# Splitting the first two loads over two queues, folding before the rotary products, and fifteen zero products at the start

### Which function is being tuned?

```python
mod = (_silu(L0_c) @ L0_wmod).reshape(L0_c.shape[0], 6, 1, -1)
sa, ca, ga, sb, cb, gb = (mod[:, 0], ..., mod[:, 5])
h = _layernorm(x, axis=-1) * (1 + ca) + sa
# attention on h
q = rmsnorm(h @ wq_a.T, q_a_ln_w) @ wq_b.T         # split into q_nope (128) and q_pe (64) for each head
ckv = h @ wkv_a.T
kv = rmsnorm(ckv[..., :KV_LORA], kv_a_ln_w)
k_pe = ckv[..., KV_LORA:][:, None, :, :]
q_pe, k_pe = apply_rope(q_pe, cos, sin), apply_rope(k_pe, cos, sin)
q_abs = jnp.einsum('bhsd,hdc->bhsc', q_nope, q_absorb)
scores = (q_abs . kv + q_pe . k_pe) * SCALE        # then mask, softmax, values, wo
x = x + ga * attention
x = x + gb * experts(_layernorm(x) * (1 + cb) + sb)
```

### Which lines change?

Four things change. The transfers of `wmod_a` and `w_in` are cut in two by partitions; the upper halves go over ScalarE's queue, ahead of the identity. `kab` and the first half of `wqn` are issued ahead of `wqp1`, `wqp2` and the rope table. TensorE folds the first 8 heads ahead of the rotary products, and VectorE's and GpSimd's programs are put in an order to suit. Fifteen zero products are made at the start, where ten were.

```diff
 # SyncE
-            sp.dma_start(wmod_a[:], wmod_a_d).then_inc(ld["mod_a"], 16)
-            sp.dma_start(w_in[:], w_in_d).then_inc(ld["win"], 16)
+            sp.dma_start(wmod_a[0:P // 2], wmod_a_d[0:P // 2]).then_inc(ld["mod_a"], 16)
+            sp.dma_start(w_in[0:P // 2], w_in_d[0:P // 2]).then_inc(ld["win"], 16)
...
+            sp.dma_start(kab[:], kab_d).then_inc(ld["kab"], 16)
+            folding_weights(0)
             sp.dma_start(wqp1[:], wqp1_d).then_inc(ld["wqp"], 16)
             for g in range(2):
                 sp.dma_start(wqp2[QL2 * g:QL2 * (g + 1), :], wqp2_d[:, g * BANK:(g + 1) * BANK]).then_inc(ld["wqp"], 16)
             sp.dma_start(rope_s[:], rope_d).then_inc(ld["rope"], 16)
-            sp.dma_start(kab[:], kab_d).then_inc(ld["kab"], 16)
-            folding_weights(0)
             folding_weights(1)
 # ScalarE
             act.dma_start(small[:], small_d).then_inc(ld["small"], 16)
+            act.dma_start(wmod_a[P // 2:], wmod_a_d[P // 2:]).then_inc(ld["mod_a"], 16)
+            act.dma_start(w_in[P // 2:], w_in_d[P // 2:]).then_inc(ld["win"], 16)
             act.dma_start(ident_s[:], ident_d).then_inc(ld["ident"], 16)
 # VectorE
             key_squares(0)
+            key_squares(1)
+            take_a2(0)
+            key_latents(0)
+            key_latents(1)
             dve.wait_ge(ld["rope"], 16)
             rotary_keys(0)
-            key_squares(1)
-            key_latents(0)
+            rotary_keys(1)
             rotary_products(0)
-            take_a2(0)
             rotary_products(1)
-            rotary_keys(1)
-            key_latents(1)
             take_a2(1)
 # GpSimd
+            latent_factor(0)
+            latent_factor(1)
             pool.wait_ge(ld["rope"], 16)
             rotary_keys(0)
-            latent_factor(0)
             rotary_keys(1)
-            latent_factor(1)
 # TensorE
-            keep_warm(10)
+            keep_warm(15)
...
             key_projections(3)
+            pe.wait_ge(ld["kab"], 16)
+            fold_queries(0)
             pe.wait_ge(cqt_done, 2)
+            pe.wait_ge(xp_done, 4)
             pe.wait_ge(ld["wqp"], 48)
             products(wqp1, wqp2, ROT_BANKS, 0, BANK)
-            pe.wait_ge(ld["kab"], 16)
-            fold_queries(0)
```

More of the change, by code:

```diff
@@ L545, in _ @@
             dve.wait_ge(mod_done, 1)
-            dve.wait_ge(ld["win"], 16)
+            dve.wait_ge(ld["win"], 32)
             dve.wait_ge(mean_mm, 1)
@@ L936, in spread_columns @@
                 return mm
-            keep_warm(10)
+            keep_warm(15)
             pe.wait_ge(csil_done, 1)
-            pe.wait_ge(ld["mod_a"], 16)
+            pe.wait_ge(ld["mod_a"], 32)
             spread_columns(CA_BANK, HID).then_inc(mod_mm, 1)
@@ L960, in _ @@
             mm.then_inc(xq_mm, 1)
-            pe.wait_ge(ld["win"], 16)
+            pe.wait_ge(ld["win"], 32)
             pe.wait_ge(cab_done, 1)
```

### What does the profiler show before the change?

How to read it: one execution, slowest core, us unless ns; L and a number is a source line. 1 busy time by engine, 2 the same in 40 slices (tenths; PEclk the granted TensorE clock), 3 DMA queues, 4 the chain that set the end, 5 groups by cost and what they waited for, 6 DMA issues and landing times.

```text
span 109.4 us, 2445 instructions; the slowest of 8 cores (106.2 to 109.4 us)
## 1 busy us (share of the span) xinstructions
PE 102.6 (94%) x884; PEld 85.3 (78%) x884; DVE 74.3 (68%) x218; ACT 66.9 (61%) x169; POOL 60.6 (55%) x54
## 2 busy tenths in 40 slices
PE   6949999999999999999999999999899999999990
PEld 6938798387958978776989898987698877688990
DVE  0016797887857687699799978787835598634471
ACT  3107467243677569598997979889698411245430
POOL 0001038995100099995390074949699897996420
PEclk9999999988888999999999999999999999999999
DMA  1898999999999999995000000000000000000001
GB/s 34 215 256 279 294 311 362 293 323 358 347 299 355 348 350 340 348 334 198 9 6 0 0 0 6 0 3 0 0 6 0 3 0 0 0 9 0 0 0 48
DMA packets 4316, 15.69 MB, mean 143 GB/s; under 512 B 592, under 2 KB 1360, under 8 KB 4048
## 3 DMA queue, kind: packets, MB, share of 16 engines
q1 hardware_dynamic: 4016, 15.44, 43.1%
q10 hardware_dynamic: 288, 0.10, 0.5%
HBM read 15.40 MB, written 0.13 MB: 142 GB/s over the span
## 4 chain that ended last, share of the span: by engine, by line
PE 67%; DMA 13%; DVE 9%; SPq 6%; issue 2%; ACT 1%; DVEq 0%; ACTq 0%
DMA wqn<-in_wqn 13%; PE ps L1098 7%; PE ps L1169 5%; PE ps L1295 5%; PE ps L1273 5%; PE ps L1163 5%; PE ps L1116 4%; PE ps L1131 4%; PE ps L1054 4%; PE ps L951 3%; PE ps L1141 3%; PE ps L1195 3%; PE ps L999 2%; PE ps L1185 2%; PE ps L915 2%
## 5 line engine op out<-in xcount | busy, mean ns | idle before, releaser
L878 POOL TENSOR_TENSOR lo_first<-w_first,w_hi 128x1536 fp32r<-128x1536 f32 x4 | 13.8, 3457 | 10.5 <-ACT w_hi L422 10.5
L800 POOL TENSOR_TENSOR rstd<-var_e,half_neg 128x4 f32<-128x4 f32 (+1 forms) x3 | 2.6, 868 | 14.7 <-DVE var_e L540 14.7
L401 ACT ACTIVATE probs<-ps,neg_use 128x128 f32<-128x128 f32 x32 | 9.1, 369 | 1.1 <-DVE neg_use L657 1.0
L493 ACT ACTIVATE act_hi<-ps 128x256 fp32r<-128x256 f32 x8 | 3.1, 385 | 8.9 <-PE ps L1282 8.9
L1163 PEld LDWEIGHTS ps<-v_either,probs_t 128*128 128x128 f32 x48 | 6.3, 189 | 2.2 <-issue 1.2
L774 DVE TENSOR_TENSOR act_lo<-ps,act_hi 128x256 fp32r<-128x256 f32 x8 | 3.4, 425 | 6.2 <-ACT act_hi L493 5.8
L1163 PE MATMUL ps<-v_either,probs_t 128*128 128x130 f32 x48 | 6.9, 279 | 0.5 <-DVE q_all L672 0.4
L928 PE MATMUL ps<-warm_mat 128*128 128x128 f32 x32 | 6.4, 374 | 1.0 <-DVE k_tok L510 1.0
L1169 PE MATMUL ps<-k_tok,probs_t 128*64 128x65 f32 x192 | 7.4, 226 | 0.0
L860 POOL TENSOR_TENSOR k_lo<-k_t,k_hi 128x512 fp32r<-128x512 f32 x1 | 1.3, 1282 | 10.4 <-ACT k_hi L442 10.4
L1169 PEld LDWEIGHTS ps<-k_tok,probs_t 128*64 128x64 f32 x192 | 6.2, 137 | 1.0
(11 more groups left out here) (222 smaller groups left out, 310.2 us busy)
## 6 DMA issues: line engine op xcount, KB each, us to landing
w_first<-in_w_exp SPq DMA_DIRECT2D x4, 768.0 KB, 21.8
wo<-in_wo SPq DMA_DIRECT2D x2, 1024.0 KB, 19.7
wqn<-in_wqn SPq DMA_DIRECT2D x2, 768.0 KB, 14.5
wqn<-in_w_exp SPq DMA_DIRECT2D x2, 768.0 KB, 24.5
x_tok<-in_xk SPq DMA_DIRECT2D x2, 512.0 KB, 10.1
wmod_b<-in_wmod_b SPq DMA_DIRECT2D x1, 768.0 KB, 22.8
x_t<-in_w_exp SPq DMA_DIRECT2D x1, 768.0 KB, 25.0
x_tok<-in_w_exp SPq DMA_DIRECT2D x1, 768.0 KB, 26.5
```

The lines of the kernel that those rows point to most:

```text
L401: act.activation(probs[:, p % 2, u * P:(u + 1) * P], sx(p % 2)[:, u * P:(u + 1) * P], ACT.Exp, bias=bias[:, u:u + 1]).then_inc(exp_x, 1)
L878: pool.tensor_tensor(w_parts[e][1][:, :, parts], w_exp[e][:, :, parts], w_parts[e][0][:, :, parts].bitcast(F32), ALU.subtract).then_inc(lo ...
```

### How fast was the old version?

| | |
|---|---|
| time of the kernel, median of 3 runs | 111.6 us (110.9 to 112.15) |
| time of the profiled execution | 111.25 us |
| span of its slowest core (core 1) | 109.4 us |
| spans of cores 0 to 7 | 108.2, 109.4, 106.2, 108.9, 107.3, 107.4, 106.6, 109.0 us |
| granted TensorE clock of cores 0 to 7, mean | 0.974, 0.974, 1.000, 0.984, 0.990, 0.990, 1.000, 0.984 |
| busy on core 1: TensorE, VectorE, ScalarE, GpSimd | 94%, 68%, 61%, 55% |
| HBM read | 15.40 MB |

### What did the forecast say?

The prediction took TensorE, 94% busy, as the bound, with late starts passing to the end. Its sum was 111.6 - 1.6 (zero products) + 0.3 (later identity) = 110.3 us, 8 times in 10 between 109.3 and 111.8 us.

### What happened to the run time?

New time over old: 1.0148, so slower.

| | before | changed |
|---|---|---|
| median | 111.45 us (4 runs, 110.9 to 112.15) | 113.45 us (4 runs, 112.46 to 114.37) |
| profiled execution | 111.25 us | 113.96 us |
| span of its slowest core | 109.4 us (core 1) | 112.1 us (core 4) |
| spans of the eight cores | 106.2 to 109.4 us | 108.4 to 112.1 us |
| query projection begins, first and last core | 9.97 and 13.40 us | 11.65 and 14.98 us |

The changed kernel is slower: the ratio is 1.0148, with a 95% interval of 1.0078 to 1.0219.

What follows compares the result with a forecast made beforehand.

Steps and rivals of the forecast that it cites:

- I take 0.3 us off for that: Start of the kernel: halved transfers push back the identity, then ScalarE's round copy, table load and query copy; costs 0.3 us.
- The halves would bring little: Start of the kernel: halved weight transfers gain little, as c's own small transfer released TensorE (6.89 us on core 1).
- The zero products: Front of TensorE: fifteen reach about 7.2 us, fill the idle and keep the clock up; cores 3 and 7 gain 1.6 us.
- the whole 1.6 us of two cores: First modulation product to first query projection: cores 3 and 7 gain 5.96 - 4.32 = 1.6 us, all taken off the time.
- Folding first costs nothing: Folding ahead of rotary products: removes 0.18 us of waiting for wqn on core 1, nothing on core 3; no loss counted.
- the turning of keys needs it only at 23 us: Rotary products: the rope table comes later, near 21 us, but turning keys needs it only at 23 us; no loss counted.
- The opposite case: Identity and rope over 1 us later, extra zero products delay a last core, two TensorE stalls: 112.8 us; over 1% slower 0.10.

### Why was the prediction wrong?

**What it said.** It forecast 110.3 us, faster by 1.3 us: 1.6 us won by five more zero products, 0.3 us lost by a later identity, nothing from folding first. Measured were 113.45 us against 111.45, slower by a factor of 1.0148 (1.0078 to 1.0219).

**The main cause.** The upper halves of `wmod_a` and `w_in` on ScalarE's queue cost 2.6 us ((1.0148 - 0.9914) x 111.45, from the two ratios to the kernel before). With the transfers whole again on SyncE's queue and all the rest of the change kept, the kernel took 110.44 us, a ratio of 0.9914; with the halving alone added to the kernel before, it took 113.92 us, a ratio of 1.0265. In the changed kernel the identity landed by 9.1 to 11.3 us instead of 5.8 to 8.8 us. The core that ended last waited 2.32 us for it and then took 1.25 us longer for the same products, at a granted clock of 0.65 on the mean.

**The step that failed: "I take 0.3 us off for that".** The prediction saw that the identity would move back, and sized it by the round copy on ScalarE alone. TensorE needs the identity too, right after the modulation, to turn the core's tokens. Behind 416 KB of halves on its own queue it came 2.5 us later on the latest core (11.3 against 8.8 us), and after the idle time the granted clock fell to 0.50. The term of 0.3 us was in truth 2.6 us.

**The halves would bring little: right, and for a reason half right.** The prediction held that c, and not the weights, released TensorE. c did come last before, but only 0.1 to 0.2 us behind the whole wmod_a, so an earlier c alone could win no more than that. It now lands by 2.4 to 3.4 us instead of 4.6 to 7.1, and the last half of wmod_a took over as the gate at 6.7 to 7.6 us. When the identity was issued ahead of the halves, wmod_a's upper half landed by 7.5 to 9.5 us instead, and the time stayed at 113.0 to 114.0 us. When all four halves went over SyncE's queue, wmod_a's last half came at 6.4 to 7.5 us, hardly sooner than in the changed kernel, but the identity was there by 4.3 to 6.4 us and the time was 110.54 us. So it is the use of the second queue, not the cut and not the order on it.

**The zero products: right in what they do, somewhat less in size.** Alone they took the kernel to 109.99 us, a ratio of 0.9897 (0.9856 to 0.9938). That is (1 - 0.9897) x 111.12 = 1.14 us, with an interval of 0.7 to 1.6 us, where 1.6 was forecast. They ended at 6.3 to 7.5 us, where 7.2 was forecast, so TensorE still idled, up to 1.20 us; but the clock stayed up, and the modulation took 2.05 us on the latest core where it had taken 2.61 us. The cores that begin later for the extra products did not come last: the last query projection began at 12.88 us instead of 13.40. That the whole 1.6 us of two cores was taken off the kernel's time had no ground in the profile: core 1 ended last before (109.4 us) and began its query projection at 11.43 us already. It lost about 2.5 us at a granted clock of 0.81 between 21 and 35 us (97.97 us from the query projection to its end, against 95.50 us on core 3), which a longer row of zero products at the start was not shown to change. The Trainium skill, "TensorE: Matmul & The Clock Gate", section "Part 1: The HAM clock gate", states that the clock gate has a level of 1.2 GHz for an idle array and 2.4 GHz for a busy one. Rows of this case agree: with the identity issued ahead of the halves, the sixteen modulation instructions took 3.65 us on core 2 at a granted clock of 0.50, and 2.02 us on core 6 at 1.00.

**Folding first costs nothing: missed, by 0.9 us on a core.** The rotary table landed near 21 us as forecast (20.8 to 21.7 us). The step that failed is "the turning of keys needs it only at 23 us": between table and keys stand GpSimd's operations, which ended at 23.9 us on one core, with TensorE idle for 0.64 us; where TensorE came earlier it waited up to 1.0 us for wqp instead. From the query projection to the end, seven of the eight cores took 95.5 to 95.7 us with the zero products alone (core 7, for one, 108.4 - 12.78 = 95.6), and all eight took 96.4 to 96.9 us with folding first added (core 3, for one, 108.5 - 11.63 = 96.9). In the time of the kernel less of it shows: 110.44 against 109.99 us, or 0.2 us by the ratios, whose intervals overlap.

**The opposite case** was named: identity and rotary table each over 1 us late, TensorE stalled in two places, 112.8 us. The measured 113.45 us is near it, and TensorE did stall in two places. But of its conditions only the late identity was met: the rotary table landed as forecast, and the zero products held up no core that was last. A time over 1% slower was given 1 chance in 10, though the change itself puts 416 KB ahead of the identity, and before, on core 1, an identity with 30 KB ahead of it landed only at 8.6 us.

**What stays open.** With the tokens of SyncE's queue and all behind them held back, the identity landed by 8.1 to 9.2 us. The rest of its lateness has not been traced to one cause, and neither has that of wmod_a's upper half at 6.3 to 7.7 us in the same run. That half came as late with all halves on SyncE's queue, so ScalarE's queue alone is not the reason. Whether the DMA engines simply take so long for the first megabyte is not shown. Nor is it shown what decides whether the clock falls behind a wait: with the identity ahead of the halves, core 2 idled 2.45 us and went on at 0.50, core 6 idled 3.17 us and went on at 1.00.

### What carries over to other kernels?

A second DMA queue was no second road here: holding one queue back brought a transfer on the other forward, on the latest core by 2.1 us. Before putting a large transfer on a queue that carries small ones, look up what stands behind it and who waits for that; a 64 KB identity behind 416 KB cost 2.6 us, more than the split could win. Size a late arrival by every engine that waits for it, and add what a fall of the clock behind the wait can cost (1.25 us here). And when a wait ends with the arrival of one transfer, ask which arrival would end it next: c came 2 to 4 us sooner and bought nothing, as wmod_a had stood only 0.1 to 0.2 us ahead of it. Last, when a gain is read on some cores, look first at what made the slowest core the slowest.

### What did the runs show of the hardware?

- Before, c's 30 KB landed 0.1 to 0.2 us after the whole wmod_a on every core, whether that was at 4.4 or at 6.9 us, though it went over the other queue. In the changed kernel, with wmod_a cut in half, it landed by 2.4 to 3.4 us, ahead of every half, the lower one among them that was issued at the same 0.73 us, and by 2.4 to 3.0 us with all the halves on SyncE's queue. The Trainium skill, "DMA: Bandwidth & Descriptors", section "Queues, rings and completion order", states that a completion is written only after every earlier write of that DMA engine, across its queues. The rows of before agree with that; no run here shows that this is the reason, and the half issued at the same time held c back in no run.
- Issuing a half takes longer than issuing a whole: 0.57 us for half of wmod_a and 0.58 us for half of w_in on SyncE, 0.38 and 0.41 us for the whole ones. SyncE's two issues took 1.15 us together where they had taken 0.79, though they moved half as much.
- How late c comes differs from core to core within one execution (4.6 to 7.1 us before) and is no property of a core: core 0 had it at 4.8 us in the kernel before and at 7.4 us with the zero products alone.
- The granted clock can stand between the two levels with TensorE busy: 0.81 on core 1 of the kernel before from about 21 to 35 us, which cost it about 2.5 us against core 3.
- The clock column does not account for every slow stretch at the start: with the halving alone, core 7's modulation took 3.44 us with the column at 1.00, where sixteen such instructions took 2.02 us on the cores of the changed kernel.
